# Layer 1 norms only its first group ahead of its products; the other seven norms stand between the products of the first batch element

## The edit

Norm's loops are split into one method for each step. Layer 1 now norms group 0 alone, with the weight merge between its two products, and does the scores and the choice for group 0 right behind it. The norms of groups 1 to 7 are placed in the loop: the centring product and the square at slots 1, 4, 8, 12, 16, 20 and 24, the variance and the roots one slot later, VectorE's two multiplies three slots later. The squares use three buffers of the attention instead of the products' own, so the first scores and the first exponentials wait until all the norms are done. The other layers keep their order; their centring product waits for the same residuals.

```diff
+    def tensor_centre(self, pe, on, g):
+        ...
+        on.wait_ge(s["residual"], base - GROUPS + g + 1)
+        on.wait_ge(s["ln_done"], base + g - 2)
+        if self.rms is not None:
+            on.wait_ge(s["rms_done"], g - 2)
+        mm(pe, self.cent[g % 3][:, :], k.center_w, cols(k.xT, g)).then_inc(s["ln_cent"], 1)
+
+    def tensor_variance(self, pe, on, g):
+        on.wait_ge(s["ln_sq"], base + g + 1)
+        on.wait_ge(s["ln_rstd"], 2 * (base + g) - 1)
+        if self.rms is not None:
+            on.wait_ge(s["rms_root"], 2 * g - 1)
+        mm(pe, self.var[:, :], k.mean_w, self.sq[g % 3]).then_inc(s["ln_var"], 1)
...
-        self.norm = Norm(k, n, self.prod, k.bank[3:7], (self.xr, self.norm_w))
+        self.norm = Norm(k, n, (*self.p, self.pt[0]), k.bank[3:7], (self.xr, self.norm_w))
...
+    CENTRED = (1, 4, 8, 12, 16, 20, 24)
+
+    def centred(self, slot, lag=0):
+        return self.CENTRED.index(slot - lag) + 1 if slot - lag in self.CENTRED else None
+
     def tensor_ahead(self, pe, on):
-
+        on.wait_ge(self.k.sem["residual"], GROUPS * self.n)
+        self.norm.tensor_centre(pe, on, 0)
         self.tensor_merge(pe, on)
-        for _ in range(3):
-            yield
+        self.norm.tensor_variance(pe, on, 0)
         self.tensor_route(pe, on, 0)
 
     def scalar_ahead(self, a, on):
-        for _ in range(4):
-            yield
-        on.wait_ge(self.k.sem["l1_small"], self.SMALL)
-        a.activation(self.a_log, self.a_log, ACT.Sigmoid, scale=-1.0).then_inc(self.k.sem["l1_decay"], 1)
+        s = self.k.sem
+        a.preload_act_table_set(EXP_AND_LN)
+        on.wait_ge(s["residual"], GROUPS * self.n)
+        self.norm.scalar_square(a, on, 0)
+        self.norm.scalar_root(a, on, 0)
+        on.wait_ge(s["l1_small"], self.SMALL)
+        a.activation(self.a_log, self.a_log, ACT.Sigmoid, scale=-1.0).then_inc(self.k.sem["l1_decay"], 1)
         self.scalar_route(a, on, 0)
         a.preload_act_table_set(EXP_AND_LN)
 
     def vector_ahead(self, v, on):
         s = self.k.sem
+        on.wait_ge(s["residual"], GROUPS * self.n)
+        self.norm.vector_normed(v, on, 0)
         self.vector_merge(v, on)
-        for _ in range(5):
-            yield
...
     def tensor(self, pe, on):
-        self.norm.tensor(pe, on, self.tensor_ahead(pe, on))
+        self.tensor_ahead(pe, on)
...
             if slot < L1_UNITS * BATCH:
                 self.tensor_product(pe, on, slot)
+            if (c := self.centred(slot)) is not None:
+                self.norm.tensor_centre(pe, on, c)
+            if (c := self.centred(slot, 1)) is not None:
+                self.norm.tensor_variance(pe, on, c)
...
+            if (c := self.centred(slot)) is not None:
+                self.norm.scalar_square(a, on, c)
+            if (c := self.centred(slot, 1)) is not None:
+                self.norm.scalar_root(a, on, c)
...
             if slot < L1_UNITS * BATCH:
                 self.vector_product(v, on, slot)
+            if (c := self.centred(slot, 3)) is not None:
+                self.norm.vector_normed(v, on, c)
```

More of the change, by code:

```diff
@@ L192, in __init__ @@
         self.cent, self.var = banks[0:3], banks[3]
+    def tensor_centre(self, pe, on, g):
+        k, s, base = self.k, self.k.sem, GROUPS * self.n
+        if self.n == 0:
+            on.wait_ge(s[f"landed{g}"], 16)
+        on.wait_ge(s["residual"], base - GROUPS + g + 1)
[4 more added lines that the diff above has]
+    def tensor_variance(self, pe, on, g):
+        k, s, base = self.k, self.k.sem, GROUPS * self.n
+        on.wait_ge(s["ln_sq"], base + g + 1)
[3 more added lines that the diff above has]
+        mm(pe, self.var[:, :], k.mean_w, self.sq[g % 3]).then_inc(s["ln_var"], 1)
     def tensor(self, pe, on, beside=iter(()), logits=None):
@@ L199, in tensor, with scalar_square, scalar_root @@
             if step < GROUPS:
[L200 to L206, removed]
+                self.tensor_centre(pe, on, step)
             next(beside, None)
             if 0 <= step - 1 < GROUPS:
[L209 to L214, removed]
+                self.tensor_variance(pe, on, step - 1)
             if logits is not None and step >= 3:
                 logits(pe, on, step - 3)
+    def scalar_square(self, a, on, g):
+        s, base = self.k.sem, GROUPS * self.n
+        on.wait_ge(s["ln_cent"], base + g + 1)
+        on.wait_ge(s["ln_done"], base + g - 2)
+        a.activation(self.sq[g % 3], self.cent[g % 3][:, :], ACT.Square).then_inc(s["ln_sq"], 1)
+    def scalar_root(self, a, on, g):
+        k, s, base = self.k, self.k.sem, GROUPS * self.n
+        on.wait_ge(s["ln_var"], base + g + 1)
+        a.activation(self.sq[g % 3], self.var[:, :], ACT.Ln, bias=k.eps_ln).then_inc(s["ln_rstd"], 1)
+        on.wait_ge(s["ln_rstd"], 2 * (base + g) + 1)
+        a.activation(self.sq[g % 3], self.sq[g % 3], ACT.Exp, scale=-0.5).then_inc(s["ln_rstd"], 1)
+        if self.rms is not None:
+            x = cols(self.rms[0], g)
+            a.activation(x, self.var[:, :], ACT.Ln, bias=k.eps_both, scale=1.0 + 1e-6).then_inc(s["rms_root"], 1)
+            on.wait_ge(s["rms_root"], 2 * g + 1)
+            a.activation(x, x, ACT.Exp, scale=-0.5).then_inc(s["rms_root"], 1)
     def scalar(self, a, on, beside=iter(())):
@@ L224, in scalar @@
             if step < GROUPS:
[L225 to L228, removed]
+                self.scalar_square(a, on, step)
             if step >= 1:
-                g = step - 1
-                on.wait_ge(s["ln_var"], base + g + 1)
-                a.activation(self.sq[g % 3], self.var[:, :], ACT.Ln, bias=k.eps_ln).then_inc(s["ln_rstd"], 1)
@@ L233, in scalar @@
[L233 to L239, removed]
@@ L240, in scalar, with vector_normed @@
-            next(beside, None)
+                self.scalar_root(a, on, step - 1)
+            next(beside, None)
+    def vector_normed(self, v, on, g):
+        k, s, base = self.k, self.k.sem, GROUPS * self.n
+        on.wait_ge(s["ln_rstd"], 2 * (base + g) + 2)
+        v.tensor_tensor(cols(k.xn, g), self.cent[g % 3][:, :], self.sq[g % 3], ALU.mult).then_inc(s["ln_done"], 1)
+        if self.rms is not None:
+            x, weight = self.rms
+            on.wait_ge(s["rms_root"], 2 * g + 2)
+            v.scalar_tensor_tensor(out=cols(x, g), in0=self.cent[g % 3][:, :], scalar=weight, in1=cols(x, g),
+                                   op0=ALU.mult, op1=ALU.mult).then_inc(s["rms_done"], 1)
@@ L242, in vector @@
     def vector(self, v, on, beside=iter(())):
-        k, s, base = self.k, self.k.sem, GROUPS * self.n
-        on.wait_ge(s["residual"], base)
+        on.wait_ge(self.k.sem["residual"], GROUPS * self.n)
         for g in range(GROUPS):
             next(beside, None)
[L247 to L253, removed]
+            self.vector_normed(v, on, g)
@@ L1578, in tensor_score @@
         m = h // 2
+        on.wait_ge(s["rms_done"], GROUPS)
         on.wait_ge(s["l1_turned"], 8 * bt + 8)
@@ L1755, in combined @@
         return None
+    CENTRED = (1, 4, 8, 12, 16, 20, 24)
+    def centred(self, slot, lag=0):
+        return self.CENTRED.index(slot - lag) + 1 if slot - lag in self.CENTRED else None
     def tensor_ahead(self, pe, on):
+        on.wait_ge(self.k.sem["residual"], GROUPS * self.n)
+        self.norm.tensor_centre(pe, on, 0)
         self.tensor_merge(pe, on)
-        for _ in range(3):
-            yield
+        self.norm.tensor_variance(pe, on, 0)
         self.tensor_route(pe, on, 0)
     def scalar_ahead(self, a, on):
-        for _ in range(4):
-            yield
-        on.wait_ge(self.k.sem["l1_small"], self.SMALL)
-        a.activation(self.a_log, self.a_log, ACT.Sigmoid, scale=-1.0).then_inc(self.k.sem["l1_decay"], 1)
+        s = self.k.sem
[4 more added lines that the diff above has]
+        on.wait_ge(s["l1_small"], self.SMALL)
+        a.activation(self.a_log, self.a_log, ACT.Sigmoid, scale=-1.0).then_inc(s["l1_decay"], 1)
         self.scalar_route(a, on, 0)
@@ L1780, in vector_ahead @@
         on.wait_ge(s["l1_decay"], L1_CLEARED)
-        for n, _ in enumerate(self.vector_route(v, on, 0)):
-            if n % 4 == 3:
-                yield
+        for _ in self.vector_route(v, on, 0):
+            pass
     def tensor(self, pe, on):
-        self.norm.tensor(pe, on, self.tensor_ahead(pe, on))
+        self.tensor_ahead(pe, on)
         beside = None
@@ L1812, in scalar @@
         s = self.k.sem
-        self.norm.scalar(a, on, self.scalar_ahead(a, on))
+        self.scalar_ahead(a, on)
         beside = None
@@ L1837, in vector @@
         s = self.k.sem
-        self.norm.vector(v, on, self.vector_ahead(v, on))
+        self.vector_ahead(v, on)
         beside, route = None, iter(())
```

## The program it belongs to

```python
xn = (x - mean(x)) / sqrt(var(x) + 1e-5)         # per token, over 128 channels
# attention of 8 heads, 5 experts each, 3 of them chosen per token and head
s_src, s_dst = sigmoid(xn @ Ws), sigmoid(xn @ Wd)   # masked to the best 3 of 5
q = sum_e(s_dst[e] * (xn @ Wq[e]));  k, v = the same with s_src and Wkv
o = softmax(q k^T / 8) v, then the mix of experts and Wo
# recurrence on the RMS norm of xn
u = (r @ in_w + in_b) * sigmoid(r @ gate_w + gate_b)
h[t] = decay * h[t-1] + (u @ b_w + b_b);  y = ((u @ c_w + c_b) * h + u @ d_w + d_b) @ out_w + out_b
```

## Where the time went without the edit

| What | Value |
|---|---|
| median of three runs | 2659.5 us (2658.11 to 2666.61) |
| profiled execution, its own time | 2656.21 us |
| profiled execution, span | 2654.4 us |
| TensorE, VectorE, ScalarE, GpSimd busy | 91%, 68%, 49%, 47% of the span |
| mean granted TensorE clock | 0.945 |
| granted clock, 292 to 324 us | 0.79 |
| granted clock, 324 to 354 us | 0.89 |
| granted clock, 354 to 384 us | 1.00 |
| TensorE busy, 384 to 444 us | 59.19 of 60 us |

### One profiled run, no edit

How to read it: one execution, slowest core, us unless ns; L and a number is a source line. 1 busy time by engine, 2 the same in 40 slices (tenths; PEclk the granted TensorE clock), 3 DMA queues, 4 the chain that set the end, 5 groups by cost and what they waited for, 6 DMA issues and landing times.

```text
span 2654.4 us, 39371 instructions
## 1 busy us (share of the span) xinstructions
PE 2406.2 (91%) x13848; PEld 1551.9 (58%) x13848; DVE 1818.3 (68%) x3844; ACT 1288.6 (49%) x3379; POOL 1249.8 (47%) x1120
## 2 busy tenths in 40 slices
PE   6688699999999999996899999999989889898888
PEld 3476345555555555555455666666554567676776
DVE  5767676777877777764588778787666666555633
ACT  4577523343343433433356677676546335454442
POOL 1554077777777777873267333432000642333431
PEclk8799799999999999997899999999999998889898
DMA  4364300000000000001831232322101360212113
GB/s 176 131 200 153 111 1 1 1 1 1 1 1 1 1 1 1 1 1 59 227 74 61 79 82 75 83 73 69 33 1 41 103 180 21 67 32 63 41 45 102
DMA packets 189333, 158.81 MB, mean 60 GB/s; under 512 B 101409, under 2 KB 168481, under 8 KB 188321
## 3 DMA queue, kind: packets, MB, share of 16 engines
q1 hardware_dynamic: 166352, 90.25, 12.7%
q0 software_dynamic: 22784, 66.05, 8.1%
HBM read 126.49 MB, written 59.51 MB: 70 GB/s over the span
## 4 chain that ended last, share of the span: by engine, by line
PE 34%; DVE 8%; ACT 5%; POOL 3%; issue 2%; DMA 1%; SPq 0%; POOLq 0%; ACTq 0%; DVEq 0%
PE bank L65 30%; PE bank L2165 4%; POOL noted_rows L609 2%; DVE work L2100 1%; ACT work L2126 1%; ACT L3365 1%; DVE work L3481 1%; DVE work L3428 0%; DVE work L2144 0%; DVE weights_odd L3481 0%; DVE work L3632 0%; DVE weights_even L3428 0%; PE bank L692 0%; DVE weights_odd L3483 0%; DVE work L3483 0%
## 5 line engine op out<-in xcount | busy, mean ns | idle before, releaser
L1539 POOL TENSOR_TENSOR work<-work 128x512 f32<-128x512 f32 x384 | 500.8, 1304 | 256.6 <-DVE work L1531 236.1
L65 PE MATMUL bank<-work 64*128 64x256 f32 (+5 forms) x4384 | 592.8, 352 | 29.4 <-DVE work L3601 7.4
L65 PEld LDWEIGHTS bank<-work 64*128 64x128 f32 (+4 forms) x4384 | 413.8, 170 | 234.0 <-issue 141.2
L65 PE MATMUL bank<-weights_odd,normed_channels 128*128 128x512 f32 (+2 forms) x1088 | 511.5, 572 | 26.3 <-DVE work L1531 24.3
L1531 DVE TENSOR_TENSOR work<-bank,work 128x512 f32<-128x512 f32 x360 | 246.0, 685 | 154.8 <-PE bank L65 154.0
L2126 ACT ACTIVATE work<-bank,work 128x256 f32<-128x256 f32 x512 | 235.5, 472 | 225.4 <-DVE work L2113 225.3
L65 PEld LDWEIGHTS bank<-weights_odd,normed_channels 128*128 128x128 f32 x1088 | 171.5, 191 | 163.5 <-DVE work L1531 93.2
L1606 ACT ACTIVATE work<-bank,work 128x256 f32<-128x256 f32 x256 | 119.0, 469 | 290.5 <-DVE work L1593 290.4
L619 POOL DMA_INDIRECT weights_even<-in_L_Wx,expert_slots x112 | 113.3, 1011 | 254.9 <-PE bank L692 187.9
L2100 DVE TENSOR_REDUCE work<-bank 128x2 f32<-128x512 f32 x256 | 164.6, 684 | 73.0 <-PE bank L65 72.9
L3072 POOL TENSOR_TENSOR weights_odd<-weights_odd 128x512 f32<-128x512 f32 x40 | 52.8, 1321 | 283.6 <-ACT weights_odd L3067 283.6
(11 more groups left out here) (357 smaller groups left out, 4250.4 us busy)
## 6 DMA issues: line engine op xcount, KB each, us to landing
filter_matrices<-in_L_filters SPq DMA_DIRECT2D x24, 512.0 KB, 8.4
work<-filter_matrices SPq DMA_DIRECT2D x16, 768.0 KB, 5.8
weights_even<-noted_rows SPq DMA_DIRECT2D x56, 132.0 KB, 2.6
noted_rows<-in_empty SPq DMA_DIRECT2D x11, 660.0 KB, 9.7
noted_rows_in<-in_empty SPq DMA_DIRECT2D x8, 660.0 KB, 10.7
weights_odd<-noted_rows_in SPq DMA_DIRECT2D x40, 132.0 KB, 2.2
work<-token_rows SPq DMA_DIRECT2D x16, 256.0 KB, 3.2
token_rows_out<-in_zeros SPq DMA_DIRECT2D x6, 640.0 KB, 19.6
```

The lines of the kernel that those rows point to most:

```text
L65: return pe.matmul(out, lhsT, rhs, start=first, stop=last, skip_group_check=True)
L1539: gp.tensor_tensor(self.sum_of(p), self.sum_of(p), self.product_of(p), ALU.add).then_inc(s["l1_add"], 1)
```

## A guess before measuring

TensorE was taken as the limit for the rest of layer 1. An earlier start of 20 us, less 12 for norm products and 2.5 for stalls, gave 5.5 us gained: 2654 us, likely within 2646 to 2663.

## On the chip

The edit hardly moved the run time (+0.48%).

The kernel became slower: 2672.89 us median of 10 runs (2667.77 to 2680.12), against 2660.54 us (2654.83 to 2666.61) for the kernel before in 10 runs. The ratio is 1.0048, with a 95% interval of 1.0034 to 1.0063, so 12.4 us by the medians. The profiled execution took 2677.45 us, its span is 2675.6 us; before it was 2656.21 and 2654.4. These two differ by 21 us, 9 more than the medians do; that part arises behind layer 1 (from the first centring product of layer 2 to the end it is 1416.7 us after and 1407.7 before) and is left out of what follows.

What follows compares the result with a forecast made beforehand.

Steps and rivals of the forecast that it cites:

- The earlier start: Entry of layer 1: choosing group 0's experts right behind its norm brings the first product from 332.70 to 312.7 us, 20 us earlier.
- The choice itself: VectorE's choice of group 0's experts, alone: 14 steps of about 0.5 us, 7.4 us with the gaps, starting at about 305.3.
- The seven pairs of norm products: Inside layer 1's first 30 products: centring and variance cost TensorE 1.7 us a group, 12 us for seven, with no slack.
- VectorE has room for its 10 us: Layer 1's loop: VectorE needs 22.6 us of 40 for its products, and the norms add about 10.
- The stalls: Layer 1's loop: 2.5 us allowed for variance waiting for the square and the exponential table reloaded after each gate's sigmoid.
- The way to slower that was named: ScalarE's roots and reloads hold VectorE, which stops products; some 2.5 us a group, near 2667 us; slower by over 0.3%: 0.13.

## Afterwards

### Why the prediction was wrong

The forecast was 2654 us, 5.5 us gained: 20 us from the earlier start, less 12 us of norm products on a full TensorE, less 2.5 us of stalls. Measured were 12.4 us lost (2672.89 us against 2660.54).

The main cause of the loss is ScalarE's activation table. In the loop the recurrence's gate sigmoid throws out the table that holds both Ln and Exp (the logarithm and exponential from which ScalarE makes its roots). After that the program as compiled loads a table ahead of each Ln and each Exp, back and forth: 24 loads of 1.28 us for six groups, 30.8 us in 30 slots that had taken 37.2 us. Asking for the joint table once behind each of the two sigmoids, and nothing else, took the kernel from a ratio of 1.0048 to 0.9994, and the 30 slots, from the first multiply to that of slot 30, from 67.7 to 53.9 us.

- The earlier start: right. Predicted were 20 us, measured 18.8 (38.6 us from the first centring product to the first multiply, then 19.8). The choice itself is as short as predicted, 7.1 us; its first step comes 12.7 us behind the centring product and not 11.2.
- The seven pairs of norm products cost TensorE 12 us, with nothing to hide them in: right. With the table kept and the variance a slot later the 30 slots take 50.6 us, 13.4 more than before; TensorE is busy 12.2 us more (48.66 against 36.45), a part of which is a slightly lower clock, and idle 1.2 us more.
- VectorE has room for its 10 us: right. It is busy 32.0 us of the 30 slots, 8.6 more than before, and what it waits for is ScalarE and TensorE.
- The stalls, 2.5 us "for the variance that waits for the square, and for the exponential table that ScalarE must load again after each gate's sigmoid": this is the step that failed. It measured 17.1 us in the 30 slots (67.7 less 50.6) and 1.8 more behind them. I had counted one load for each sigmoid, where there is one for each root activation. The square that stands too close ahead of its variance is the smaller part: 3.3 us, by the run that moved the variance one slot later with the table kept (53.9 to 50.6 us). The rest, 13.8 us, is the loads. The split holds for this order of mending only: the same slot more, with all loads in place, made the 30 slots longer (74.5 us).
- The way to slower that was named was this: roots and reloads hold VectorE in every group, VectorE stops the double-buffered products, 2.5 us a group. The reloads and the size came, 17 us over seven groups; the path was mostly another. Of TensorE's waits in the 30 slots 10.7 us ended with a square, for which the in-order variance product stood still, and 2.5 us with a multiply of VectorE, the first product's wait left out. VectorE did wait for roots, 13.4 us in all; whether that alone would have stopped the products, had the variance not, no run shows. Slower by over 0.3% was given a chance of 0.13. It should have been worked out. The trace of the kernel before shows that ScalarE loads one table at the gate's sigmoid (330.90 us) and another at the next exponential (376.20 us). By the rows of the change, the chain of one group on ScalarE is four loads, 5.1 us, and 3.2 us of work, 8.3 us, against the 4.8 us of four slots of 1.2 us.

How the 17.1 us came about is read from TensorE's row in the run without these defects (table kept, variance a slot later) beside that of the change. First the change, then the other (stretch of the 30 slots, its length, busy time of TensorE, its weight loads, VectorE, ScalarE and GpSimd with instructions, granted clock, DMA):

```profile
312.70:380.40 67.70, 53.75 (x115) 22.32 (x115) 32.03 (x50) 59.59 (x70) 29.66 (x23) 0.88 0.03 13
```

```profile
313.50:364.10 50.60, 48.66 (x116) 21.26 (x117) 31.76 (x49) 31.01 (x48) 29.49 (x23) 0.94 0.05 17
```

TensorE stood still for 13.95 us and not 1.94, which is 12.0 us more, and was busy 5.1 us longer (53.75 against 48.66) with the same matmuls, at a granted clock of 0.88 and not 0.94. Together that is the 17.1 us.

The Trainium skill, on its page "ScalarE: Activation LUTs", section "Table sets: the hidden batching unit", says that Ln followed by Exp takes one load, as one set has both. The traces agree only where the program asks for that set: in the kernel before, eight such pairs ran on the load at 292.52 us; after a gate's sigmoid, without it, each of the four activations of a group had its own. The Trainium skill, on the same page "ScalarE: Activation LUTs", section "What ACT_TABLE_LOAD costs", gives 1283 ns for the load, which the rows show, and a drain of 1380 ns besides, which they do not: the load at 327.50 us starts within 0.02 us of the end of the activation ahead of it, and its own activation follows at 328.79. Here the measurement decides.

The cost is not a price per load. 30.8 us of loads made the 30 slots 13.8 us longer, and two things decide how much of a load comes through. The first is its place. The loads of groups 2 to 4 alone cost 10.4 us to the end of the products, those of groups 5 to 7 alone a net 2.5 us, both against the kernel with the table kept. In the trace the early half pushes the second gate's sigmoid back, and everything behind it on ScalarE. The second is TensorE's clock. In the change the stops of 4.00 and 4.60 us were each followed by a stretch at its lower level, 1.2 GHz. After the first the granted clock from 333 to 336 us was 0.50. After the 4.60 us wait that ended at 351.25 us the granted clock was at that level for the next 5 us, and neighbouring pairs of matmuls started 1.7 to 1.9 us apart and not 0.85. Not every stop is followed by one: with the loads in groups 5 to 7 alone TensorE stopped for 2.20, 1.81 and 2.47 us, and the granted clock was 1.00 from 319.2 us to the end of the 30 slots. The windows over the run-up to the long wait's end and over the slow stretch, in the kernel after, in the same columns:

```profile
344.40:351.20 6.80, 2.25 (x6) 0.70 (x4) 2.94 (x5) 6.72 (x9) 2.39 (x3) 0.91 0.00 0
351.30:356.30 5.00, 5.00 (x6) 2.01 (x7) 0.00 (x0) 4.09 (x5) 0.99 (x1) 0.50 0.00 0
```

The granted clock over the 30 slots is 0.88 in the change, 0.91 with the table kept, 0.94 with the variance a slot later besides, 0.94 with the loads in groups 5 to 7 alone, and 0.95 before.

What the change was worth without its defects is then known: with the table kept and the variance a slot later the kernel ran at 0.9973 (0.9959 to 0.9988) of the time before. By the traces it is 5.7 us from the first centring product to the end of the products (902.84 to 897.17). That this is so near the 5.5 us of the forecast is partly chance: the sum had 20, 12 and 2.5 us, and the run has 19.0 us from the start, 13.4 us lost in the 30 slots, and next to nothing behind them. Two small things stay open. In three of the runs (the table kept; the same with the variance a slot later; the loads in groups 2 to 4 alone) the stretch from the last multiply of layer 1 to layer 2 was 3.1 to 4.6 us longer than before, at a granted clock of 0.65 to 0.69 instead of 0.79; the change itself and the other two runs do not show it. And moving the variance a slot later with all the loads made the 30 slots 6.8 us longer than in the change; why, was read from one timeline, not tested.

### What to carry to other kernels

Before activations are moved between others, write down which table each one needs in the new order, and look whether the compiled program loads one per activation: a pair of functions that share a set may still alternate between two sets once a third function has thrown the joint one out. Ask for the joint set again right behind the intruder. And where an in-order TensorE is the limit, what is threaded into it costs its full matmul time, so the gain is only the idle time at the front less that. Look also at what stands ahead of each partner that it waits for: one more slot of distance gained 3.3 us here where the partner was free, and cost 6.8 us where it was full.

### What the runs showed of the hardware

A table load is 1283 ns in every instance (147 of them in the kernel after), and an activation whose input is ready starts with its end. What surprised is how unevenly a fixed number of them costs: twelve loads 10.4 us in one place and a net 2.5 us in another. Distance did not help as long as ScalarE was full: with all 24 loads, a slot more between square and variance made the 30 slots 74.5 us long instead of 67.7; with two loads in their place it made them 50.6 instead of 53.9. And a stop of TensorE can cost twice: behind the stop of 4.60 us its granted clock was 0.50 for 5 us, while stops of 1.81 to 2.47 us in another run left it at 1.00, and one of 1.99 us in a third did not.
